# Reordering VectorE's copies in a mixture-of-experts loop, and loading expert numbers one step ahead

**Trace summary.** How to read it: one execution, slowest core, us unless ns; L and a number is a source line. 1 busy time by engine, 2 the same in 40 slices (tenths; PEclk the granted TensorE clock), 3 DMA queues, 4 the chain that set the end, 5 groups by cost and what they waited for, 6 DMA issues and landing times.

```text
span 206.9 us, 5039 instructions
## 1 busy us (share of the span) xinstructions
PE 199.6 (96%) x1890; PEld 137.0 (66%) x1890; DVE 152.2 (74%) x350; ACT 107.0 (52%) x185; POOL 64.9 (31%) x77
## 2 busy tenths in 40 slices
PE   7999999999999999999999999999999999999990
PEld 6776888688756867788786554645455454488780
DVE  2999897194729715889457888887879778777984
ACT  2477435738343543111153697879778979860000
POOL 1000677365402100000274354665475213310000
PEclk9999999999999999999999999999999999999999
DMA  5999993000399999980063345444544221248992
GB/s 129 297 415 421 421 420 143 0 3 0 105 431 426 434 318 414 352 367 5 2 190 117 101 155 155 152 128 169 169 153 120 96 97 76 81 132 306 398 378 109
DMA packets 11720, 43.36 MB, mean 210 GB/s; under 512 B 1584, under 2 KB 1584, under 8 KB 10288
## 3 DMA queue, kind: packets, MB, share of 16 engines
q1 hardware_dynamic: 8352, 32.54, 41.4%
q0 software_dynamic: 3200, 10.49, 15.4%
q10 hardware_dynamic: 144, 0.00, 0.0%
HBM read 33.59 MB, written 9.44 MB: 208 GB/s over the span
## 4 chain that ended last, share of the span: by engine, by line
PE 80%; DVE 7%; DMA 4%; ACT 4%; issue 3%; POOL 0%; SPq 0%; POOLq 0%; DVEq 0%; ACTq 0%
PE bank L454 72%; PE bank L736 5%; DVE xs L1335 4%; DMA back<-y_dram 3%; PE bank L540 2%; DMA y_dram<-ys,dst_rows 1%; DVE xs L1081 1%; DVE xT L1033 1%; PE bank L554 1%; ACT xn L834 1%; ACT dnW L946 1%; ACT kap L818 1%; POOL y_dram L438 0%; ACT ys L953 0%; ACT sh_dn_hi L957 0%
## 5 line engine op out<-in xcount | busy, mean ns | idle before, releaser
L454 PE MATMUL bank<-xT,sh_gu 128*128 128x512 f32 x192 | 46.0, 394 | 0.1
L454 PEld LDWEIGHTS bank<-xT,sh_gu 128*128 128x128 f32 x192 | 35.4, 188 | 7.8 <-DVE xT L1033 0.3
L454 PE MATMUL bank<-guW,gT 128*32 128x256 f32 x480 | 40.3, 381 | 0.0
L454 PE MATMUL bank<-moe_gu,gT 128*32 x160 | 39.9, 381 | 0.0
L430 POOL DMA_INDIRECT grow<-xn_dram,src_rows x20 | 20.2, 1008 | 41.4 <-DVE src_rows L1237 32.9
L438 POOL DMA_INDIRECT y_dram<-ys,dst_rows x20 | 20.0, 1002 | 32.1 <-ACT ys L953 32.1
L1280 DVE COPY guW<-moe_gu 128x1024 f32 x40 | 27.7, 697 | 3.0 <-issue 2.0
L454 PEld LDWEIGHTS bank<-moe_gu,gT 128*32 128x32 f32 x160 | 16.6, 110 | 16.2 <-issue 7.9
L941 ACT COPY guW<-moe_gu 128x1024 f32 x20 | 20.9, 1048 | 5.6 <-PE bank L454 3.8
L946 ACT COPY dnW<-moe_dn 128x512 f32 x40 | 22.7, 616 | 0.4 <-PE bank L454 0.4
L454 PE MATMUL bank<-moe_dn,hT 128*32 x40 | 20.6, 598 | 1.3 <-issue 0.2
(11 more groups left out here) (164 smaller groups left out, 352.1 us busy)
## 6 DMA issues: line engine op xcount, KB each, us to landing
moe_gu<-moe_gu_t SPq DMA_DIRECT2D x4, 2048.0 KB, 13.6
moe_dn<-moe_dn_t SPq DMA_DIRECT2D x2, 2048.0 KB, 8.5
back<-y_dram SPq DMA_DIRECT2D x7, 512.0 KB, 8.1
xs<-x SPq DMA_DIRECT2D x2, 1024.0 KB, 12.4
sh_raw<-sh_gu_t SPq DMA_DIRECT2D x1, 2048.0 KB, 15.3
ctxN<-ctx_n SPq DMA_DIRECT2D x1, 2048.0 KB, 16.1
xn_dram<-xn SPq DMA_DIRECT2D x2, 1024.0 KB, 15.1
out<-xs SPq DMA_DIRECT2D x8, 256.0 KB, 4.3
```

The lines of the kernel that those rows point to most:

```text
L454: return nc.tensor.matmul(o, w, m, start=start, stop=stop)
```

**Old kernel.**

| what | value |
|---|---|
| time, median of 3 runs | 208.91 us (208.87 to 209.19) |
| the profiled execution's own time, and its span | 208.64 us, 206.9 us |
| TensorE busy (matmul) | 199.6 us, 96% of the span |
| VectorE busy | 152.2 us, 74% |
| ScalarE busy | 107.0 us, 52% |
| chain that ended last | TensorE 80%, VectorE 7%, DMA 4%, ScalarE 4% |
| first gate-up matmuls of three even steps | 130.51, 137.51 and 144.51 us: 7.00 us for a pair of steps |
| first and last gT copy, start | 106.4 and 173.6 us |

**Task.**

```python
x = x + xattn(layernorm(x), ctx)
def ffn(x2):                               # x2 = layernorm(x), 1024 x 512
    g_s, u_s = split(x2 @ shared_w_gate_up.T)          # 512 + 512
    shared_out = silu(g_s) * u_s @ shared_w_down.T
    topk_vals, topk_idx = top_k(softmax(x2 @ gate_w.T), 2)   # 16 experts
    topk_vals = topk_vals / sum(topk_vals)
    gu = einsum('th,eih->eti', x2, w_gate_up)          # 128 + 128 per expert
    act = silu(g) * u
    out_e = einsum('eti,ehi->eth', act, w_down)
    return einsum('eth,te->th', out_e, combine) + shared_out
x = x + ffn(layernorm(x))
```

**Change tried.** In VectorE's loop, an even step now copies hT ahead of the first guW copy; the activation product of the following odd step (`mul_h(s + 1)`) is issued in the even step, ahead of the gT copy; an odd step keeps the order guW, hT, guW, gT. On VectorE and ScalarE, the load of a slot's expert numbers becomes a call of its own (`experts_in`). On ScalarE it stands at the head of the step two before its use, ahead of silu; on VectorE the loads stand ahead of the activation products. The operations themselves and their number stay the same, and TensorE's and GpSimd's programs are not touched.

```diff
 # ScalarE
+            def experts_in(s):
+                if s < NS:
+                    experts[s] = experts_of(mybir.EngineType.Activation, s)
+
             def copy_gu(s):
                 ge(act, gu_done, s - 1)
-                experts[s] = experts_of(mybir.EngineType.Activation, s)
                 e = experts[s][3]
...
             def step(s):
+                experts_in(s + 2)
                 act.wait_ge(gu_done, s + 1)
...
+            experts_in(0)
+            experts_in(1)
             act.wait_ge(up_done, 2 * SC - 1)
             copy_gu(0)
 # VectorE
+            def experts_in(s):
+                if s < NS:
+                    experts[s] = experts_of(mybir.EngineType.DVE, s)
+
             def copy_gu(s, q):
-                if s not in experts:
-                    experts[s] = experts_of(mybir.EngineType.DVE, s)
                 e = experts[s][q]
...
             def step(s):
-                mul_h(s)
-                if s == NS - 1:
-                    down_lo(2)
-                copy_dn(s)
-                if s + 2 < NS:
-                    copy_gu(s + 2, 1)
-                if s < NS - 1:
-                    out_h(s)
-                if s + 2 < NS:
-                    copy_gu(s + 2, 2)
-                    tokens_out(s + 2)
+                if s % 2 == 0:
+                    experts_in(s + 2)
+                    mul_h(s)
+                    copy_dn(s)
+                    if s < NS - 2:
+                        out_h(s)
+                        copy_gu(s + 2, 1)
+                        copy_gu(s + 2, 2)
+                        experts_in(s + 3)
+                        mul_h(s + 1)
+                        tokens_out(s + 2)
+                    else:
+                        out_h(s)
+                else:
+                    if s == NS - 1:
+                        mul_h(s)
+                        down_lo(2)
+                    copy_dn(s)
+                    if s + 2 < NS:
+                        copy_gu(s + 2, 1)
+                        out_h(s)
+                        copy_gu(s + 2, 2)
+                        tokens_out(s + 2)
...
+            experts_in(0)
+            experts_in(1)
             dve.wait_ge(up_done, 2 * SC - 2)
             copy_gu(0, 1)
```

**Forecast.** The prediction took TensorE to bound the expert loop, at 7.00 us a pair of steps; nine or ten pairs times 0.27 us gave 2.4 to 2.7 us less, so 206.4 us, range 205.4 to 207.8 us.

**Effect.** New time over old: 0.9939, so faster.

The changed kernel takes 208.19 us (median of 20 runs), the kernel before 209.38 us (median of 20 runs): a ratio of 0.9939, 95% interval 0.9919 to 0.9959, or 1.2 to 1.3 us less. That is faster, by half of what was forecast. The ratio leaves out one of the 20 executions of the changed kernel, which fell in a slower state of the chip.

What follows compares the result with a forecast made beforehand.

Steps and rivals of the forecast that it cites:

- TensorE stood still for 0.32 us once a pair: Expert loop: one down product starts 0.54 us after the last gate-up group, the other 0.22; the 0.32 us difference is a wait.
- The forecast of 0.27 us a pair: Expert loop: gain claimed for each pair of steps, after perhaps 0.05 us of the 0.32 us wait remains.
- it waited for hT: Down product waits for VectorE's hT copy, behind guW and loads; the change readies hT 0.4 to 0.6 us sooner.
- ScalarE's dnW copies came next: Same down product's next limit: dnW copies ending about 0.1 us ahead of hT, moving up by 0.15 us.
- the next activation ahead of gT costs nothing: VectorE: gT copy delayed by under half a microsecond, but gate-up needs it only about a microsecond later.
- Nine or ten pairs: Expert loop: number of pairs of steps claimed to gain 0.27 us each.
- the loop's gain reaches the end: After the loop TensorE is still the busy engine, so nearly all of the gain should reach the end.
- the 2.5 us that were forecast: Whole kernel: claimed gain, given as a sum of 2.4 to 2.7 us from nine or ten pairs.

**Why the prediction had the wrong wait and half the gain.**

The main cause of the measured outcome: ScalarE's load of expert numbers moved off the path from silu to the dnW copies, which set the start of one down product in each pair of steps. With ScalarE's loads alone moved, and VectorE's program as before, the loop was 1.67 us shorter (64.19 to 62.52 us; the kernel took 206.81 us, ratio 0.990). There hT held the product in three of eight pairs, for 0.06 to 0.19 us; VectorE's own early loads take that away, and so does its new order. With all parts of the change eight pairs went from 7.00 to 6.73 us, and VectorE's new order gave back 0.87 us at the end of the loop. The sum, 8 x 0.27 - 0.87 = 1.3 us, is what the loop lost in length (1.30 us), and the median fell by 1.19 us (209.38 to 208.19 us, ratio 0.9939).

- **That TensorE stood still for 0.32 us once a pair, and that this was to be had: right.** The start of the down product after the last gate-up group went from 0.54 to 0.27 us. The forecast of 0.27 us a pair was exact.
- **That it waited for hT, which VectorE's new order would bring sooner: wrong, and the step that failed.** With VectorE's new order alone, hT was ready 0.65 us ahead of the down product (0.25 us before), the pair still took 7.00 us, and the kernel became slower (210.26 us, ratio 1.005, interval 1.0022 to 1.0077). With the loads alone moved, on both engines, and VectorE's old order kept, the pair took 6.73 us and the kernel 207.34 us (ratio 0.9911). In the pair that I read, hT (end 142.13) and dnW (end 142.03) both stood shortly before 142.38, and I took the later end for the releaser. The same trace had a pair that tells them apart: hT ended at 170.02, dnW (168.98 + 1.14) at 170.12 and the down product began at 170.47. There hT ended 0.45 us ahead of the product while dnW kept its 0.35 us. Over the eight pairs of before, dnW's distance is 0.35 to 0.36 us but for one of 0.44, and hT's runs from 0.23 to 0.53 us.
- **That ScalarE's dnW copies came next and would move up by 0.15 us: mis-sized.** They were first, and moved by 0.27 us, because the 0.15 us of idle time on the row isn't all that the load took: guW began 0.43 us after silu before and 0.17 us after it now, 0.26 us less. The load itself took 0.31 us from 139.5, most of it beside silu (139.51 to 139.79), and only its tail showed as idle time. That the forecast of 0.27 us a pair came out exactly is luck: it was worked out from a wrong wait and a price too low.
- **That the next activation ahead of gT costs nothing, as gate-up has a microsecond to spare: right in pairs with turns, wrong in the last.** Where two turns stand ahead of an even step's gate-up, no wait appeared. Step 18 has no turns left, and TensorE stood 0.83 us for gT. With gT put ahead of the activation in the last even step that copies, and only there, 0.52 us stayed; with the whole old order there, none did, and the loop was 0.85 us shorter than with the change. Most of this loss is thus hT ahead of guW: VectorE idles 0.55 us until hT can be copied, time in which the old order copies a guW. The 0.87 us are 0.71 us between the down products of slots 16 and 17 and 0.16 us between the next two.
- **Nine or ten pairs: eight.** The first pair had no such wait (3.00 us before and 2.99 after from its turns to its down product), and the last lost.
- **That the loop's gain reaches the end: right.** The loop was 1.30 us shorter and the median of the times 1.19 us.

So the sum was too large by one or two pairs and by the 0.87 us at the end, and the kernel with the loads alone, without the reordering, comes nearer to the 2.5 us that were forecast: its loop is 2.14 us shorter than before, and its time 1.9 us (207.34 us, where the kernel before took 209.22 us in the same series).

**What to carry to other kernels.**

When several waits of one instruction end within a few tenths of a microsecond of each other, compare the same place in several repetitions of the loop: the true releaser kept its distance here, the other drifted. Where both keep it, as in the changed kernel (dnW 0.35 us, hT 0.37 us), only a run that moves one of them tells. Price a register load by the distance between the starts of the instructions around it, and move it ahead of a wait that the engine has anyway. When a loop's order is changed, read its first and last turns separately, since work that hides a delay may be missing there.

**What was not expected of the hardware.**

The load of expert numbers cost ScalarE 0.26 us behind silu, and nothing visible at the head of the step. The view by source line (L274, ScalarE) has the load as a row of ScalarE's sequencer (ACTq): its duration in ns (least, median, most), and its start in us. Before, in the window 138.5 to 140.5 us, and after, in the window 134 to 139 us:

```profile
L274 ACTq TENSOR_LOAD <-quarter_exp x1: 308/308/308, 139.5 to 139.5; - x1
```

```profile
L274 ACTq TENSOR_LOAD <-quarter_exp x1: 305/305/305, 136.1 to 136.1; - x1
```

The load takes as long in both. Before, it starts when silu does, although silu had been waiting for 1.19 us: in the program it stands behind a wait of its own (`ge(act, gu_done, s - 1)` in `copy_gu`), for the same count of finished gate-up groups as silu's. After, it stands ahead of such a wait and runs at 136.1, beside the dnW copies (135.98 to 137.12 in ScalarE's timeline). The Trainium skill, "Advanced Engine Details and Errata", section Sequencer and Instruction Queues, says that the sequencer pushes an engine's instructions into a queue, where they wait for their semaphores, and executes control instructions itself. The trace after agrees, as the load runs while a copy is at work. That before it was its own wait that held the load is argued from the program and the start time; no run here left the load behind silu without that wait.

The readback of y behind the last scatter, on the way to the end, took 4.62, 5.44, 5.54, 5.71, 5.94, 6.57 and 6.98 us in the profiled executions whose chain passes through it, with no order that follows the change. The longest and the shortest differ by 2.36 us, more than the whole effect; what sets it, no run here shows.
